# Attention over edges: VectorE weighs six of a visit's eight tiles, ScalarE two

### Which function is being tuned?

```python
Wh_src = Wh[src]
attn = (jnp.concatenate([Wh_src, Wh_dst], axis=-1) * a[None]).sum(-1)
attn = jax.nn.leaky_relu(attn, negative_slope=0.2) + edge_feat @ W_e.T
max_v = jax.ops.segment_max(attn, dst, num_segments=N)
exp_v = jnp.exp(attn - max_v[dst])
denom = jax.ops.segment_sum(exp_v, dst, num_segments=N)
alpha = exp_v / (denom[dst] + 1e-09)
agg = jax.ops.segment_sum(alpha[..., None] * Wh_src, dst, num_segments=N)
```

### Which lines change?

One constant goes from 5 to 6. VectorE's last weighing instruction of a visit covers tiles 2 to 5 instead of 2 to 4, and ScalarE's loop over tiles starts at 6 instead of 5.

```diff
--- before
+++ after
@@ phase_attention
         GH = G * H
-        GV = 5
+        GV = 6
         PH = 3 * H
```

### What does the profiler show before the change?

The page is one execution under the profiler, slowest core; times in us unless marked ns, Lnnn a source line. Parts: engine busy times, 40 slices in busy tenths (PEclk is TensorE's granted clock), DMA queues, the critical chain, the costliest instruction groups (busy, mean ns, idle before and its releaser), DMA issues. The chain is left out here.

```text
span 9406.9 us, 147577 instructions
## 1 busy us (share of the span) xinstructions
PE 5214.3 (55%) x37721; PEld 4633.7 (49%) x38033; DVE 5519.2 (59%) x16969; ACT 2415.8 (26%) x8210; POOL 6668.1 (71%) x6860
## 2 busy tenths in 40 slices
PE   5677777777523333333337777777773333333334
PEld 5566666666423333333336777777773333333333
DVE  6899999999842222222258888888884222222223
ACT  2566666666510000000023333333331000000001
POOL 2677777777457777777757777777774777777774
PEclk7899999999755555555558888888885665665666
DMA  5222222222222222222242222222224222222223
GB/s 197 61 52 52 52 52 52 52 52 52 66 76 52 52 53 52 52 52 52 52 105 59 58 59 59 59 59 59 58 54 108 53 53 53 53 53 53 53 53 106
DMA packets 485161, 587.52 MB, mean 62 GB/s; under 512 B 234979, under 2 KB 363559, under 8 KB 485069
## 3 DMA queue, kind: packets, MB, share of 16 engines
q0 software_dynamic: 227104, 500.09, 20.8%
q1 hardware_dynamic: 257742, 86.41, 3.7%
q10 hardware_dynamic: 224, 0.10, 0.0%
HBM read 520.64 MB, written 65.45 MB: 62 GB/s over the span
## 5 line engine op out<-in xcount | busy, mean ns | idle before, releaser
L485 POOL DMA_INDIRECT s_rows<-table,s_slots x3328 | 3182.2, 956 | 1079.4 <-issue 1002.4
L1347 PE MATMUL s_pagg<-s_hot,s_rows 128*128 128x128 f32 x6656 | 1544.6, 426 | 2712.6 <-DMA s_rows<-table,s_slots 2712.6
L1347 PEld LDWEIGHTS s_pagg<-s_hot,s_rows 128*128 128x128 f32 x6656 | 1438.4, 328 | 2818.8 <-issue 2818.8
L485 POOL DMA_INDIRECT a_rows<-table,a_slots x1664 | 1643.4, 988 | 577.8 <-issue 493.0
L485 POOL DMA_INDIRECT p_rows<-table,p_slots x1664 | 1603.2, 963 | 520.3 <-issue 506.9
L1331 DVE TENSOR_TENSOR sums<-sums,s_pagg 128x128 f32 x416 | 120.2, 289 | 2832.5 <-PE s_pagg L1347 2832.5
L1516 PE MATMUL p_pagg<-p_hot,p_prod 128*128 128x128 f32 (+1 forms) x9984 | 1457.0, 318 | 563.5 <-issue 507.9
L1516 PEld LDWEIGHTS p_pagg<-p_hot,p_prod 128*128 128x128 f32 (+1 forms) x9984 | 1422.1, 221 | 598.4 <-issue 598.4
L1116 DVE TENSOR_REDUCE a_tmax<-a_pz 128x4 f32<-128x512 f32 x1664 | 1134.7, 686 | 16.5 <-PE a_pz L922 6.7
L922 PE MATMUL a_pz<-a_partsT,a_pick 96*128 96x128 bf16 x6656 | 664.2, 223 | 129.4 <-DVE a_tmax L1116 73.7
L1424 ACT ACTIVATE p_prod<-p_rows,p_fac 128x128 f32<-128x128 f32 x1664 | 508.8, 388 | 632.2 <-DMA p_rows<-table,p_slots 632.2
(11 more groups left out here) (267 smaller groups left out, 7399.3 us busy)
## 6 DMA issues: line engine op xcount, KB each, us to landing
s_rows<-table,s_slots POOLq DMA_INDIRECT x3328
a_rows<-table,a_slots POOLq DMA_INDIRECT x1664
p_rows<-table,p_slots POOLq DMA_INDIRECT x1664
x<-n_xout SPq DMA_DIRECT2D x42, 448.0 KB
table<-n_hout SPq DMA_DIRECT2D x42, 448.0 KB
t_eft<-in_ef POOLq DMA_DIRECT2D x14, 960.0 KB
shx<-t_fac SPq DMA_DIRECT2D x14, 960.0 KB, 6.2
p_fac<-shx SPq DMA_DIRECT2D x208, 64.0 KB
```

What stands on the lines that cost most here:

```text
L485: g.indirect_dma_start(rows[:, r, t, 0:width], None, table, bass.IndirectOffsetOnAxis(slots[:, r * G + t:r * G + t + 1], 0)).then_inc(land ...
L1347: ins = pe.matmul(pagg[:, q, 0:P], rows[:, r, t, :], hot[:, q, t, :], start=(t == 0), stop=(t == G - 1))
```

### How fast was the old version?

| what | value |
|---|---|
| time, median of 3 runs | 9380.15 us (9370.28 to 9380.42) |
| profiled execution, time | 9408.54 us |
| profiled execution, span | 9406.9 us |
| VectorE busy in the span | 5519.2 us (59%) |
| ScalarE busy in the span | 2415.8 us (26%) |
| GpSimd busy in the span | 6668.1 us (71%) |
| TensorE busy in the span | 5214.3 us (55%) |

### What did the forecast say?

VectorE was taken to bound the attention stage. Its wider last weighing added 208 x 0.128 = 26.7 us, with nothing credited for ScalarE: 9380 + 27 = 9407 us, range 9393 to 9421 us.

### Did it help?

Run time stayed within half a per cent, up by 0.14%.

The changed kernel takes 9392.44 us (median of 20 runs, 9379.87 to 9401.72), the kernel before 9378.63 us (20 runs, 9366.58 to 9386.93). The ratio is 1.0014 with a 95% interval of 1.0007 to 1.0020: slower by 13.8 us, with an interval of about 7 to 19 us. The direction is the forecast one, the size half of it.

What follows compares the result with a forecast made beforehand.

Steps and rivals of the forecast that it cites:

- the failed step: Attention stage, VectorE's last weighing: 208 x 0.128 = 26.7 us added to VectorE, nearly all of it on the path.
- VectorE as the limit: Attention stage: VectorE sets the pace, busy 483.20 of 500 us, with hardly any idle time spent waiting for another engine.
- The price of a tile: VectorE's last weighing instruction: 128 more elements cost (550 - 293) / 2 = 128 ns, by slope.
- ScalarE's relief off the path: Attention visit: four of twelve activations fewer gain ScalarE 0.88 us, off the path since nothing on VectorE waits for it.
- GpSimd follows VectorE, with a little more slack: Attention stage gathers: GpSimd waits for VectorE's weighed rows (16.8 us), so it follows VectorE, with a little more slack.
- The named way to no change: GpSimd's gathers set the pace; VectorE's longer instruction fills 0.35 us idle per visit: about 9380 us; within 0.2%, chance 0.16.

### Why was the prediction right in its direction and wrong in its size?

- **Main cause of the measured outcome.** VectorE sets the pace of the attention stage, and its last weighing instruction of a visit grew from 0.550 to 0.681 us: 208 x 0.131 = 27.2 us more work. About half of that was taken back by two things behind it in VectorE's own stream (the failed step, below). The kernel became 13.8 us slower (9378.63 to 9392.44 us), and 11.1 us when it was timed again. With that half of the change alone, ScalarE still running its twelve activations, it took 9398.4 us beside 9377.3, and the stage was as long as with both halves (2183.3 against 2184.2 us). With the ScalarE half alone (the sixth tile weighed by nobody) it took 9379.1 us beside 9381.5, no difference.
- **VectorE as the limit: right.** It is busy 483 of 500 us before and 486 after. An extra tile put into the first weighing instruction instead cost its full price and more, 34.5 us, of which some 10 us are not explained.
- **The price of a tile: right.** The slope between the instructions of one and three tiles gave 0.128 us; the wider one took 0.131 us more.
- **ScalarE's relief off the path: right, as far as it was resolved.** Its half alone moved the time by -2.4 us, with an interval of about -11 to +6 us. VectorE's half alone was timed at +21.1 us, and 21.1 - 2.4 is 5 us more than the whole change's 13.8; the intervals overlap, and whether a few us of relief hide there is open.
- **The failed step: "208 x 0.128 = 26.7 us added to VectorE, nearly all of it on the path".** The time an instruction adds is not its length but how much later the ones behind it finish, and here two things behind it took some back.
  - *The loop's back edge.* Once in four visits, where the loop turns, the next visit's first instruction (the node offsets, `a_rel`) starts 1.01 us after the start of the last weighing, whether that is 0.55 or 0.68 us long. No other engine ends this wait; that VectorE's sequencer spends it on the branch and the next turn's registers is likely from the place, but not shown. In 52 visits the wider instruction filled idle time: 52 x 0.131 = 6.8 us. The prediction had this idle time before it (11.1 us in 24 waits that no engine ends, 7.8 us after) and did not see that the widened instruction stands directly ahead of it. With the tile moved to the first weighing, the idle time at an edge went back from 0.33 to 0.46 us.
  - *Holding by gathers.* In 55 of 208 visits of the kernel before, `a_rel` was held until the running gather of GpSimd ended, mostly for 0.43 instead of 0.22 us. After, it starts 0.13 us later in the visit, mostly 0.67 instead of 0.53 us into a gather, so that less of the gather is left: where it is held, it takes 0.29 us. The time above 0.222 us went from 11.6 and 7.9 us (two traces with five tiles) to 3.4, 2.3 and 1.7 us (three with six), 7.3 us less in the mean. With `a_rel` made by a tensor_tensor, which no gather held in 416 cases, one more tile lengthened the stage by 19.8 us instead of 9.9 (single traces of one kind of kernel differ by some 5 us).
  - The sum by these measurements is 27.2 - 6.8 - 7.3 = 13.1 us; the stage grew by 9.9 us in the mean of the traces and the time by 13.8 and 11.1 us. Read from one start to the next on VectorE, the weighing instructions took 20.9 us more (27.2 less the edges), `a_rel` and the short instruction behind it (`a_top`) 8.3 us less, and all others together 2.7 us less. Those 2.7 us are not explained.
- **"GpSimd follows VectorE, with a little more slack": right in the slack, its evidence weak.** GpSimd's idle time in 1000 us went from 245.1 to 249.9 us. But the waits that were read as its following, 16.8 us for VectorE's weighing, fell to 3.1 us although that weighing now ends later, so this row says little about who follows whom.
- **The Trainium skill on the holding.** The page "SBUF — State Buffer", section "Who interferes with whom", says of VectorE's two-port modes, which a tensor_scalar can enter, and GpSimd: "Whoever issues first gets the shared pair for the whole instruction; the other **fully blocks**". The traces agree in part. In that of the kernel before, `a_rel` took 0.43 us and ended with the gather in most visits in which it started 0.53 us into it; in 14 others it took 0.23 us and the gather ran for 1.44 us instead of 0.97. But 55 `a_rel` that started 0.30 to 0.46 us into a gather were not held, so it is not the whole gather as recorded that holds. Whether `a_rel` ran in a two-port mode, and which instruction of VectorE the long gathers waited for, no trace shows. The page also reckons that a tensor_tensor does not take what descriptor generation writes through; that `a_rel` in this form was never held (longest 0.24 us) agrees.
- **The named way to no change: not borne out.** It had GpSimd's gathers as the real pace. Then a longer VectorE instruction would cost nothing, but it cost 34.5 us in the first weighing, and a shorter `a_rel` would gain nothing, but with the tensor_tensor the five-tile stage went from 2175.0 and 2170.1 to 2151.8 us. The time did come out within 0.2% of before, to which the prediction gave a chance of 0.16, but in another way than this one.

### What carries over to other kernels?

On the engine that sets the pace, price a longer instruction by what stands behind it: a back edge's idle time directly behind takes up the growth for nothing, and the same element work placed elsewhere in the turn has no such cover (here 34 against 14 us, part of the difference not explained). Before forecasting a shift of 0.1 us per turn, look at a short instruction's minimum, median and maximum: a spread of 217 to 431 ns with one shape says that something holds it, and a shift changes how often and how long. Work taken from an engine that the pacing one does not wait for is worth nothing by itself; time that half alone before counting on it.

### What did the runs show of the hardware?

- In the trace of the kernel before, a tensor_scalar of 128x8 f32 on VectorE took 0.22 us free. Started some 0.53 us into an indirect gather of GpSimd, it took 0.43 us and ended with the gather of 0.97 us, or took 0.23 us while the gather took 1.44 us; started 0.30 to 0.46 us in, it was never held. The same subtraction as a tensor_tensor took 0.16 us and was never held.
- In the same trace 181 of the stage's 1664 gathers took over 1.1 us, and 178 of these overlapped an `a_far`, the bf16 tensor_tensor of 0.69 us; the gathers that overlapped none took 0.95 us in the mean. What delayed them was not isolated.
- At this loop's back edge VectorE's next instruction came 1.01 us after the start of the last one, in kernels where that one was 0.55 us long and in kernels where it was 0.68 us long.
- Where the extra 128 elements of a weighing stood within the visit changed the kernel by 9411.76 - 9392.44 = 19.3 us (20.7 us if each is taken against the kernel before timed beside it), with the same work and the same number of instructions.
